# Keys and values of a decoder's second attention moved up against the last batch of the retention

## The chip, the cores and the metric

One core of a Trainium2 chip runs the whole decoder in one launch. The metric is the device time of that launch in microseconds (us). The engines are TensorE (PE; PEld is its weight load), VectorE (DVE), ScalarE (ACT), GpSimd (POOL) and SyncE (SP), whose queue issues all transfers (DMA). Each engine works through its own list in order; semaphores tie the lists together.

## The reference

Two decoder layers with a layer norm behind each part work on x of 8 batches x 100 tokens x 512 features, with a context of 8 x 722 x 512. Layer 0: a long convolution, an attention over the context, a low-rank feed-forward part. Layer 1: a retention, a second attention over the same context with a mask, and a feed-forward part of three products. The part around the change:

```python
q, k, v = proj(Wq), proj(Wk), proj(Wv)              # retention, 16 heads of 32
qk = einsum('bhtd,bhsd->bhts', rope(q), rope(k)) / sqrt(32) * decay
out = einsum('bhts,bhsd->bhtd', qk, v)
out = group_norm(out) * gn_weight + gn_bias          # per token and head
x = layernorm(x + out @ Wo)
q = (x @ Wq) * scale                                 # second attention
k, v = split(ctx @ Wkv)                              # needs no x
x = layernorm(x + softmax(mask(q @ k.T)) @ v @ Wproj + bproj)
```

## The kernel before

Every product is made of three matmuls (`three`, line 340 and after it) from a high and a low half of both operands: ScalarE rounds to the high half (`..._hi`), VectorE or GpSimd subtracts it for the low half (`..._lo`). So each weight block (128 x 1024) goes through SP (load into one of two `raw` buffers), ScalarE (`weights_hi`) and GpSimd (`split_lo`) or VectorE (`weights_lo`); `w_split` counts finished blocks, and SP loads a block when the one two before it has been split.

**Retention.** A loop over 8 batches (0 to 7), pipelined by hand: `retention_pe`, `retention_act`, `retention_dve` and `retention_pool` each hold one step of their engine's list. In step b TensorE multiplies the decayed scores of batch b by its values in four groups (`weighted`), computes the values and scores of batch b+1, turns the group norm of batch b-1 (transposes into `psJ`) and multiplies it by Wo (into `psT`, upper half). VectorE multiplies the scores by `decay`, splits them, takes group sums, and makes the row norm (`norm`, `norm_apply`) of batch b-2. ScalarE rounds, and applies the group norm's weight and bias. GpSimd squares the deviations and takes the roots (`groot`, and `root` for the row norms). SP moves the queries of each batch into blocks (`query_blocks`), and after the last one loads the context, the bias row and then wk, wv, wq, wo of the second attention.

**Between retention and attention** the lists are written out without a loop. TensorE, after step 7: transposes of x for batches 0 to 5; step 8 without a current batch (the group norm of batch 7 turned, 20 matmuls on the identity, `keep_running`, and batch 7's output); 18 more such matmuls; the first key group of batch 0 in two halves (`keys(1, 0, 0, i)`); the transposes of batches 6 and 7; the six value blocks (`values(1, 0, j)`); eight queries (`query`), two halves of four; two further keys; then the attention's own loop. A query waits until its bank's last result was taken, a value block likewise.

**Queues behind that.** ScalarE and VectorE follow the same order. GpSimd: the end of the retention with the splits of wk, wv, wq, then `pads(5)`, three fills of ones (lines 594 to 597), then the split of wo. SP: loads of wq, the first keys out, loads of wo, and then

```python
sp.wait_ge(A.pads, 8)
attention_loads(1)     # keys_in(1,0,0), keys_in(1,0,1), queries_out of 0..3, ...
```

The query results go out of two buffers (`qst`): `query_hi` of query u (from the third on) waits until the one two before it has left for DRAM, and only then its bank comes free.

**Memory.** wk and wv of the attention lie on the retention's turned queries and keys; wq on the retention's Wo; the context's halves `cT` on its query blocks `qbd`, its values `vb` and outputs `r_o`, `r_oT`; the attention's values `vv` on `decay`, the probabilities and the group norm's tiles (value blocks 0 to 2 on the first two, 3 to 5 reach the group norm's); its key tile `kS` on the retention's weights.

Of the kernel before, what the change touches and what calls it, by code (L numbers as in the profile page):

```python
# [64 lines left out]
EARLY = NB - 2  # L65
# [11 lines left out]
def decoder_kernel(nc, d):  # L77
# [20 lines left out]
    with ctx:  # L98
# [106 lines left out]
        vb = pair("vb", [T, D])  # L205
        r_o, r_oT = at("r_o", [P, C, T], fp32), pair("r_oT", [P, C, T])
# [13 lines left out]
        qs = pair("qs", [P, C, T])  # L220

# [333 lines left out]
        def _(pool):  # L555
# [162 lines left out]

            def retention_pool(b, prev=True, before=True, after=True):
                if prev:  # L720
                    wait_apart(pool, R.g_dev, b)
                    nc.gpsimd.tensor_tensor(gsq[:, :], gd[:, :], gd[:, :], ALU.mult).then_inc(R.g_sq, 1)
                    wait_apart(pool, R.g_sum2, b)
                    nc.gpsimd.tensor_scalar(geps[:, :], gsum2[:, :], 1.0 / HD, EPS, ALU.mult, ALU.add)\
                      .then_inc(R.g_eps, 1)
                    wait_apart(pool, R.g_eps, b)
                    nc.gpsimd.tensor_tensor(groot[:, :], geps[:, :], mhalf[0:T, :], ALU.pow).then_inc(R.g_root, 1)
# [48 lines left out]
        def _(act):  # L776
# [55 lines left out]
            def values_hi(L, b, j):  # L832
                B = b + NB * L
                act.wait_ge(A.v_mm, NKC * B + j + 1)
                if j == 0:
# [3 lines left out]
                                     v_bank[j][0:n, 0:D].rearrange("p (r e c) -> p r e c", e=2, c=HD), ACT.Copy)\  # L839
# [234 lines left out]
            def retention_act(b, cur=True, prev=True, after=True, ahead=True):  # L1074
                if cur:
                    probs_hi(b, 0)
                    probs_hi(b, 1)
                if after:
                    operands_hi(b + 1)
                if cur:  # L1080
                    probs_hi(b, 2)
                    probs_hi(b, 3)
                if prev:
                    act.wait_ge(R.to_mm, b)
                    wait(act, R.o_lo, b - 1)
                    for c in range(C):
                        last = nc.scalar.activation(r_o[:, c, :], psJ[:, c * T:(c + 1) * T], ACT.Identity,
                                                    bias=col("gnb", c), scale=col("gnw", c))
                    last.then_inc(R.o_affine, 1)
                    act.wait_ge(R.o_affine, b)  # L1090
                    nc.scalar.activation(r_oT.hi[:, :, :], r_o[:, :, :], ACT.Copy).then_inc(R.o_hi, 1)
# [20 lines left out]
            retention_act(NB - 1, after=False)  # L1112
# [4 lines left out]
            for c in range(C):  # L1117
# [12 lines left out]
            for j in range(NKC):  # L1130
                values_hi(1, 0, j)
            for u in range(2 * C):
                query_hi(1, u)
            for i in range(2):
# [85 lines left out]
        def _(dve):  # L1220
# [45 lines left out]
            def values_lo(L, b, j):  # L1266
# [3 lines left out]
                                        v_bank[j][0:n, 0:D].rearrange("p (r e c) -> p r e c", e=2, c=HD),  # L1270
# [332 lines left out]
            def retention_dve(b, cur=True, prev=True, before=True, after=True):  # L1603
# [13 lines left out]
                if cur:  # L1617
                    decayed(0)
                    decayed(1)
                if after:  # L1620
                    queries_part_lo(b + 1)
                if cur:
                    p_lo(0)
                    p_lo(1)
                if prev:
                    dve.wait_ge(R.g_sq, b)
                    nc.vector.tensor_reduce(gsum2[:, :], heads(gsq[:, :]), AX.X, ALU.add).then_inc(R.g_sum2, 1)
                if cur:
                    decayed(2)
                if cur:  # L1630
                    decayed(3)
                if before:
                    norm(LN_RET + b - 2, b - 2, None, psT[0:T, KA:KA + D], x_res[:, b - 2, :])
                if cur:
                    p_lo(2)
                if prev:
                    dve.wait_ge(R.g_root, b)
                    nc.vector.tensor_tensor(heads(gd[:, :]), heads(gd[:, :]), spread(groot), ALU.mult)\
                      .then_inc(R.g_norm, 1)
                if cur:  # L1640
                    p_lo(3)
                if before:
                    norm_apply(LN_RET + b - 2, 0, y[:, 0, :], b - 2)
                if prev and not cur:
                    for n in range(EARLY):
                        transposed_lo(LN_RET + n, n)
                    context_lo(1, 0)
                if prev:
                    dve.wait_ge(R.o_hi, b)
                    nc.vector.tensor_tensor(r_oT.lo[:, :, :], r_o[:, :, :], r_oT.hi[:, :, :], ALU.subtract)\  # L1650
                      .then_inc(R.o_lo, 1)
                if cur:
                    dve.wait_ge(R.pv_mm, C * b + C)
                    nc.vector.tensor_reduce(gsum[:, :], heads(psO[0:T, 0:D]), AX.X, ALU.add).then_inc(R.g_sum, 1)
                    dve.wait_ge(R.g_sum, b + 1)
                    nc.vector.tensor_scalar(gneg[:, :], gsum[:, :], -1.0 / HD, None, ALU.mult).then_inc(R.g_mean, 1)
                    dve.wait_ge(R.g_mean, b + 1)
                    nc.vector.tensor_tensor(heads(gd[:, :]), heads(psO[0:T, 0:D]), spread(gneg), ALU.add)\
                      .then_inc(R.g_dev, 1)
# [10 lines left out]
            retention_dve(NB, cur=False, after=False)  # L1670
            dve.wait_ge(ln_in, LN_RET + NB)
            for c in range(1, C):
                context_lo(1, c)
            retention_dve(NB + 1, cur=False, prev=False, after=False)

            for i in range(2):
                keys_lo(1, 0, 0, i)
            for b in range(EARLY, NB):
                transposed_lo(LN_RET + b, b)
            for j in range(NKC):  # L1680
                values_lo(1, 0, j)
            for u in range(2 * C):
                query_lo(1, u)
            for i in range(2):
# [635 lines left out]
```

## Time and profile before

| | us |
|---|---|
| median of 3 runs | 2248.8 |
| lowest, highest run | 2246.24, 2252.46 |
| span of the profiled execution | 2235.7 |
| TensorE busy | 2087.0 (93%) |
| VectorE, ScalarE, GpSimd busy | 1024.8, 952.4, 788.5 |

The span runs from the first to the last instruction of one execution; the launch around it is in the median and not in the span. Rows below give a start on the span's axis and a length. Brackets at a row's end give the idle time of the engine ahead of it and what ended it. `x2` is two like instructions in a row. Lines of the profile are those of the listing above. Matmuls overlap, so from one to the next is less than the length of one.

### The profile page before, as it was taken

The page shows a single profiled execution, that of the slowest core. Times are in us where ns is not written, and L with a number is a line of the kernel's source. Part 1 is how long each engine was busy: PE and PEld are TensorE (multiplying, and loading weights), DVE is VectorE, ACT ScalarE, POOL GpSimd, SP SyncE. Part 2 cuts the span into 40 slices and gives each one's busy share as a digit, 9 for nine tenths or more (in the row PEclk, how much of TensorE's full clock was granted, in tenths as well). Part 3 has the DMA queues.
Part 4 walks back from the last instruction along what each step waited for, and adds up shares of the span by engine and source line. Part 5 has one row for each costly group of instructions (what it writes and reads, how often), then busy time and mean ns, then how long its engine had stood idle before and what let it go on. Part 6 is the DMA issues. An engine that isn't in the chain of part 4 may idle for free.

```text
span 2235.7 us, 36685 instructions
## 1 busy us (share of the span) xinstructions
PE 2087.0 (93%) x12648; PEld 1926.7 (86%) x12648; DVE 1024.8 (46%) x1683; ACT 952.4 (43%) x1663; POOL 788.5 (35%) x637
## 2 busy tenths in 40 slices
PE   4899999999789897899999999899999999999997
PEld 4788888888677776888888888799999999999987
DVE  7566676666663584366666666555200003000032
ACT  2356565556652443356655555522222224111141
POOL 0434333333556445134433323332222323222244
PEclk9999999999889998999999999899999999999999
DMA  5465655545411122556555554211111111211123
GB/s 171 133 162 151 161 139 145 149 134 147 118 41 34 30 75 74 168 149 166 155 148 138 158 141 120 82 58 65 57 60 62 59 63 57 65 57 57 65 75 96
DMA packets 140378, 233.86 MB, mean 105 GB/s; under 512 B 49240, under 2 KB 93528, under 8 KB 140184
## 3 DMA queue, kind: packets, MB, share of 16 engines
q1 hardware_dynamic: 140312, 232.99, 36.1%
q8 instruction: 40, 0.66, 0.1%
q14 instruction: 26, 0.21, 0.0%
HBM read 174.12 MB, written 55.53 MB: 103 GB/s over the span
## 4 chain that ended last, share of the span: by engine, by line
PE 76%; DVE 8%; ACT 4%; POOL 4%; issue 3%; DMA 3%; SPq 1%; DVEq 0%; POOLq 0%; ACTq 0%
PE psS L340 14%; PE psS L342 14%; PE psS L341 14%; PE psO L1849 5%; PE psJ L340 4%; PE psJ L341 3%; PE psJ L342 3%; PE psS L1808 3%; PE psT L340 2%; PE psT L1835 2%; PE psT L341 2%; PE psT L342 2%; PE psS L1835 2%; DVE psS L1282 1%; PE psO L340 1%
## 5 line engine op out<-in xcount | busy, mean ns | idle before, releaser
L761 POOL TENSOR_TENSOR fw_lo<-raw,fw_hi 128x1024 fp32r<-128x1024 f32 x96 | 235.2, 2450 | 540.7 <-ACT fw_hi L1067 540.6
L340 PE MATMUL psS<-hid_hi,fw_hi 128*128 128x400 f32 x1152 | 397.8, 345 | 3.5 <-DVE hid_lo L1731 2.9
L342 PE MATMUL psS<-hid_hi,fw_lo 128*128 128x400 f32 x1152 | 398.6, 346 | 0.0
L341 PE MATMUL psS<-hid_lo,fw_hi 128*128 128x400 f32 x1152 | 398.2, 346 | 0.0
L578 POOL TENSOR_TENSOR pT<-p,pT 128x600 fp32r<-128x600 f32 x128 | 188.8, 1475 | 529.3 <-ACT pT L860 527.9
L1282 DVE TENSOR_REDUCE psS<-psS 100x1 f32<-100x722 f32 x256 | 234.7, 917 | 152.4 <-PE psS L1808 152.0
L1731 DVE TENSOR_TENSOR hid_lo<-h_act,hid_hi 128x800 fp32r<-128x800 f32 x32 | 40.8, 1341 | 528.1 <-ACT hid_hi L1178 528.1
L340 PEld LDWEIGHTS psS<-hid_hi,fw_hi 128*128 128x128 f32 x1152 | 216.9, 188 | 7.3 <-DVE hid_lo L1731 5.1
L342 PEld LDWEIGHTS psS<-hid_hi,fw_lo 128*128 128x128 f32 x1152 | 218.2, 189 | 0.0
L340 PE MATMUL psJ<-cT_hi,wk_hi 128*128 128x362 f32 (+1 forms) x512 | 182.0, 356 | 37.8 <-DVE cT_lo L1276 15.4
L341 PEld LDWEIGHTS psS<-hid_lo,fw_hi 128*128 128x128 f32 x1152 | 216.9, 188 | 0.0
L1849 PE MATMUL psO<-pT,vv 128*96 128x200 f32 (+1 forms) x1536 | 190.1, 262 | 3.6 <-DVE heads_sum L1304 2.3
L1067 ACT ACTIVATE fw_hi<-raw 128x1024 fp32r<-128x1024 f32 x96 | 101.2, 1056 | 183.1 <-PE psS L342 183.0
L1849 PEld LDWEIGHTS psO<-pT,vv 128*96 128x96 f32 (+1 forms) x1536 | 163.9, 165 | 13.1 <-DVE pT L1288 2.7
L341 PE MATMUL psJ<-cT_lo,wk_hi 128*128 128x362 f32 (+1 forms) x512 | 170.7, 333 | 0.0
L342 PE MATMUL psJ<-cT_hi,wk_lo 128*128 128x362 f32 (+1 forms) x512 | 170.7, 333 | 0.0
L1808 PE MATMUL psS<-kS,qS 97*100 97x512 f32 (+1 forms) x512 | 142.0, 347 | 30.8 <-DVE psS L1282 14.8
L340 PEld LDWEIGHTS psJ<-cT_hi,wk_hi 128*128 128x128 f32 x512 | 99.2, 194 | 44.8 <-issue 15.8
L1808 PEld LDWEIGHTS psS<-kS,qS 97*100 97x100 f32 x512 | 76.4, 166 | 56.6 <-DVE psS L1282 24.8
L1288 DVE TENSOR_TENSOR pT<-psS,pT 128x600 fp32r<-128x600 f32 x128 | 99.2, 775 | 37.5 <-ACT psS L851 37.5
L1304 DVE TENSOR_REDUCE heads_sum<-psO 96x200 f32<-96x400 f32 x128 | 72.2, 564 | 95.7 <-PE psO L1849 94.5
L848 ACT ACTIVATE pT<-psS 128x600 fp32r<-128x600 f32 x128 | 86.1, 673 | 54.2 <-PE psS L1835 54.1
(340 smaller groups left out, 4448.1 us busy)
## 6 DMA issues: line engine op xcount, KB each, us to landing
kS<-k_parts SPq DMA_DIRECT2D x384, 180.5 KB
raw<-ffn_dram SPq DMA_DIRECT2D x96, 512.0 KB, 3.6
k_parts<-kst SPq DMA_DIRECT2D x64, 362.0 KB, 3.3
k_parts<-kst SPq DMA_DIRECT2D x64, 360.0 KB, 3.0
ctx_raw<-ctxT_dram SPq DMA_DIRECT2D x32, 361.0 KB, 3.9
qS<-q_parts SPq DMA_DIRECT2D x192, 50.0 KB, 2.6
q_parts<-qst SPq DMA_DIRECT2D x16, 400.0 KB, 2.5
ctx_late<-ctxT_dram SPq DMA_DIRECT2D x14, 362.0 KB, 4.7
```

The costliest lines, as they stand in the source:

```text
L340: nc.tensor.matmul(out, st[0], mv_[0], start=first, stop=False)
L341: nc.tensor.matmul(out, st[0], mv_[1], start=False, stop=False)
L342: return nc.tensor.matmul(out, st[1], mv_[0], start=False, stop=last)
L578: nc.gpsimd.tensor_tensor(pT[:, h % 4, :, T:2 * T], p[:, t % 2, :].rearrange("p (k t) -> p k t", k=NKC), pT[:, h % 4, :, 0:T], ALU.subtrac ...
L761: nc.gpsimd.tensor_tensor(fw.lo[:, e, :], raw[:, e, :], fw.hi[:, e, :], ALU.subtract)\
L848: nc.scalar.activation(pT[:, h % 4, :, 0:T].rearrange("p (i k) t -> p i k t", i=2), st_view[0].rearrange("p i (k t) -> p i k t", k=HK), AC ...
L1067: nc.scalar.activation(fw.hi[:, e, :], raw[:, e, :], ACT.Copy).then_inc(w_hi, 1)
L1282: nc.vector.tensor_reduce(nraw[:, h % 2:h % 2 + 1], psS[0][0:T, 0:KEYS], AX.X, ALU.max, negate=True)\
L1288: nc.vector.tensor_tensor(pT[:, h % 4, :, T:2 * T].rearrange("p (i k) t -> p i k t", i=2), st_view[h % 2].rearrange("p i (k t) -> p i k t" ...
L1808: mm = nc.tensor.matmul(psS[0][0:T, k0:k0 + kn], qS[0:SROWS, h, :], kS[0:SROWS, g % 2, j, k0:k0 + kn], start=True, stop=True)
L1835: mm = nc.tensor.matmul(st_bank[h % 2][0:n, k0:k0 + T], kS[0:TROWS, g % 2, j, KC * k:KC * k + n], qS[0:TROWS, h, :], start=True, stop=True)
L1849: mm = nc.tensor.matmul(psO[0:STACK, 2 * T * e:2 * T * (e + 1)], vv[0:n, k, t, 2 * HD * e:2 * HD * e + STACK], pT[0:n, h % 4, k, :], start ...
```

## The change

The memory: `vb`, `r_o` and `r_oT` move from the region of `cT` to the one behind `kst`, on the retention's weights, so that the context may be split into `cT` while they live. Step 8 and the empty step 9 of the four retention functions are taken apart into small functions (`groups_turned`, `retention_output`, `group_affine`, `deviation_squares`, `group_roots`, `square_sums`, `group_norm`, `retention_output_lo`) and placed by hand among keys and values. Both runs of `keep_running` at the end go. wk's low halves move from GpSimd to VectorE, into step 7. The transposes of x take two banks in turn in place of four, and value block 3 of the first batch takes another bank. SP's list does not change.

```diff
 # memory, banks
-        vb = pair("vb", [T, D])
-        r_o, r_oT = at("r_o", [P, C, T], fp32), pair("r_oT", [P, C, T])
+        top[0] = conv_at
+        vb = pair("vb", [T, D])
+        r_o, r_oT = at("r_o", [P, C, T], fp32), pair("r_oT", [P, C, T])
-            return bank4[n % 4][:, 0:C * T]
+            return bank4[2 * (n % 2)][:, 0:C * T]
 # GpSimd, after step NB - 1
-            retention_pool(NB, after=False)
-            for i in range(2):
-                split_lo("wk1", i, wk)
-            retention_pool(NB + 1, prev=False, after=False)
-            for i in range(2):
-                split_lo("wv1", i, wv)
+            pool.wait_ge(w_split, BLOCKS["wv1"])
+            split_lo("wv1", 0, wv)
+            deviation_squares(NB)
+            split_lo("wv1", 1, wv)
+            root(LN_RET + NB - 2, 0)
+            group_roots(NB)
+            root(LN_RET + NB - 1, 0)
+            pool.wait_ge(ln_x, LN_RET + NB)
             for i in range(2):
                 split_lo("wq1", i, wqo)
             pool.wait_ge(ln_in, LN_RET + NB)
             pool.wait_ge(w_split, BLOCKS["wq1"] + 2)
             pads(5)
 # ScalarE, in step NB - 1 ahead of the group norm's affine step
+                if not after:
+                    act.wait_ge(R.s_mm, C * NB)
+                    for c in range(C):
+                        context_hi(1, c)
 # ScalarE, list
             retention_act(NB - 2, ahead=False)
+            act.wait_ge(R.q_low, NB)
+            act.wait_ge(R.k_ready, NB)
+            for i in range(2):
+                weights_hi("wk1", i, wk)
             retention_act(NB - 1, after=False)
-            for b in range(EARLY):
-                transposed_hi(LN_RET + b, b)
-            for i in range(2):
-                weights_hi("wk1", i, wk)
-            for c in range(C):
-                context_hi(1, c)
-            retention_act(NB, cur=False, after=False)
             for i in range(2):
                 weights_hi("wv1", i, wv)
             for i in range(2):
                 keys_hi(1, 0, 0, i)
-            for b in range(EARLY, NB):
+                for b in (2 * i, 2 * i + 1):
+                    transposed_hi(LN_RET + b, b)
+            values_hi(1, 0, 0)
+            values_hi(1, 0, 1)
+            group_affine(NB)
+            values_hi(1, 0, 2)
+            for b in (4, 5):
                 transposed_hi(LN_RET + b, b)
+            act.wait_ge(ln_in, LN_RET + NB)
             for i in range(2):
                 weights_hi("wq1", i, wqo)
...
 # VectorE, in step NB - 1
+                if not after:
+                    for i in range(2):
+                        weights_lo("wk1", i, wk)
                 if prev:
+                    retention_output_lo(b)
+                if not after:
+                    for c in range(C):
+                        context_lo(1, c)
 # VectorE, list after step NB - 1
+            keys_lo(1, 0, 0, 0)
+            square_sums(NB)
+            retention_norm(NB - 2)
+            for b in (0, 1):
+                transposed_lo(LN_RET + b, b)
+            keys_lo(1, 0, 0, 1)
+            norm_apply(LN_RET + NB - 2, 0, y[:, 0, :], NB - 2)
+            for b in (2, 3):
+                transposed_lo(LN_RET + b, b)
+            values_lo(1, 0, 0)
+            group_norm(NB)
+            values_lo(1, 0, 1)
+            retention_output_lo(NB)
+            values_lo(1, 0, 2)
+            for b in (4, 5):
+                transposed_lo(LN_RET + b, b)
+            retention_norm(NB - 1)
+            norm_apply(LN_RET + NB - 1, 0, y[:, 0, :], NB - 1)
+            for j in range(3, NKC):
+                values_lo(1, 0, j)
...
 # TensorE, list after step NB - 1
-            for b in range(EARLY):
-                transpose_x(LN_RET + b, b)
-            retention_pe(NB, cur=False, after=False)
-            keep_running(psO, 18)
             for i in range(2):
                 keys(1, 0, 0, i, weights="wk1")
-            for b in range(EARLY, NB):
-                transpose_x(LN_RET + b, b)
-            pe.wait_ge(tx_lo, LN_RET + NB)
+                for b in (2 * i, 2 * i + 1):
+                    transpose_x(LN_RET + b, b)
             pe.wait_ge(w_split, BLOCKS["wv1"] + 2)
-            for j in range(NKC):
+            values(1, 0, 0)
+            values(1, 0, 1)
+            pe.wait_ge(A.k_lo, 8 * NB + 2)
+            groups_turned(NB)
+            values(1, 0, 2)
+            for b in (4, 5):
+                transpose_x(LN_RET + b, b)
+            retention_output(NB)
+            for j in range(3, NKC):
                 values(1, 0, j)
-            pe.wait_ge(A.v_lo, NKC * (NB + 1))
+            transpose_x(LN_RET + 6, 6)
             pe.wait_ge(w_split, BLOCKS["wq1"] + 2)
             for u in range(2 * C):
+                if u % C == 0:
+                    pe.wait_ge(tx_lo, LN_RET + NB // 2 * (1 + u // C))
+                if u < 2:
+                    pe.wait_ge(A.v_lo, NKC * (NB + 1) - 1 + u)
                 query(1, wqo, u)
+                if u == 1:
+                    transpose_x(LN_RET + 7, 7)
```

## Rows read from the trace of the kernel before

**Rows 1.** Chain that ended last, in order of time: start, us, what.

```profile
922.63 0.48 ACT kst L830
```

**Rows 2.** Stretches: length, busy PE, PEld, DVE, ACT, POOL; clock, DMA share, GB/s.

```profile
874.20:878.60 4.40, 0.00 (x0) 0.00 (x0) 4.40 (x2) 0.47 (x1) 3.67 (x2) 1.00 0.35 119
878.60:882.40 3.80, 3.75 (x14) 3.68 (x15) 0.00 (x0) 0.00 (x0) 0.00 (x0) 0.55 0.65 234
...
902.90:920.60 17.70, 17.70 (x97) 17.70 (x98) 3.45 (x6) 3.03 (x6) 0.00 (x0) 1.00 0.40 141
```

**Rows 3.** In order of time (start, us): output taken, applied; first query.

```profile
851.66 0.69 DVE L1492 TENSOR_TENSOR y<-psT,x_res 100x512 f32<-100x512 f32 x1 [2.16 <-PE psT L342]
...
854.63 0.55 DVE L1237 TENSOR_SCALAR x_res<-y,mv,rstd 100x512 f32<-100x512 f32 x1 [0.76 <-POOL rstd L605]
...
902.89 0.45 PE L340 MATMUL psS<-xT_hi,wqo_hi 128*128 128x400 f32 x1 [1.40 <-DVE vv L1269]
```

**Rows 4.** In order of time: ScalarE's probabilities and weights; SP's load of wk.

```profile
835.69 1.02 ACT L1062 ACTIVATE pb_hi<-p_raw 100x400 fp32r<-100x400 f32 x2 [2.77 <-DVE p_raw L1608]
...
857.81 1.99 ACT L788 ACTIVATE wk_hi<-raw 128x1024 fp32r<-128x1024 f32 x2
...
831.13 0.81 SPq L360 DMA_DIRECT2D raw<-wk_dram  x2
```

**Rows 5.** DMA issues, KB each, median us to landing: first wk, then both.

```profile
raw<-wk_dram SPq DMA_DIRECT2D x1, 512.0 KB, 8.1
...
raw<-wk_dram SPq DMA_DIRECT2D x2, 512.0 KB, 8.5
```

**Rows 6.** In order of time: TensorE, batch 7 and the output behind.

```profile
836.89 0.26 PE L340 MATMUL psO<-vb_hi,pb_hi 100*100 100x32 f32 x1 [0.49 <-DVE pb_lo L1614]
...
843.21 0.33 PE L340 MATMUL psO<-vb_hi,pb_hi 100*100 100x32 f32 x1
...
845.04 0.33 PE L342 MATMUL psO<-vb_hi,pb_lo 100*100 100x32 f32 x1
846.19 0.75 PE L340 MATMUL psT<-rqo_hi,r_oT_hi 128*100 128x512 f32 x1 [0.82 <-DVE r_oT_lo L1650]
```

**Rows 7.** One line's instructions (L1401): ns min/median/max, first and last start.

```profile
L1401 DVE TENSOR_TENSOR wk_lo<-raw,wk_hi x2: 1226/1226/1226, 6.7 to 7.9; 128x1024 fp32r<-128x1024 f32 x2
```

**Rows 8.** In order of time: VectorE, output's low half, context's low halves.

```profile
845.56 0.58 DVE L1650 TENSOR_TENSOR r_oT_lo<-r_o,r_oT_hi 128x400 fp32r<-128x400 f32 x1 [2.62 <-ACT r_oT_hi L1091]
...
869.00 1.73 DVE L1276 TENSOR_TENSOR cT_lo<-ctx_more,cT_hi 128x722 fp32r<-128x722 f32 x2
```

**Rows 9.** In order of time: GpSimd's root, its split of wq, its last fill.

```profile
849.88 2.91 POOL L727 TENSOR_TENSOR groot<-geps,mhalf 100x16 f32<-100x16 f32 x1
...
884.74 4.82 POOL L561 TENSOR_TENSOR wqo_lo<-raw,wqo_hi 128x1024 fp32r<-128x1024 f32 x2 [6.87 <-ACT wqo_hi L788]
...
895.99 1.43 POOL L597 MEMSET qS<- 3x1600 f32 x1
```

**Rows 10.** In order of time: first key, its taker, first value.

```profile
871.91 0.41 PE L340 MATMUL psJ<-cT_hi,wk_hi 128*128 128x362 f32 x1
...
874.21 0.47 ACT L830 ACTIVATE kst<-psJ 128x362 fp32r<-128x362 f32 x1 [5.05 <-PE psJ L342]
...
884.50 0.51 PE L340 MATMUL psS<-wv_hi,cT_hi 128*128 128x512 f32 x1 [1.37 <-DVE xT_lo L1243]
```

**Rows 11.** In order of time: SP's first keys and queries, ScalarE's first query.

```profile
897.45 1.28 SPq L398 DMA_DIRECT2D kS<-k_parts  x3
...
900.98 0.64 SPq L402 DMA_DIRECT2D kS<-mask_bias  x1
906.53 6.93 SPq L410 DMA_DIRECT2D q_parts<-qst  x4
...
905.39 0.50 ACT L819 ACTIVATE qst<-psS 128x400 fp32r<-128x400 f32 x1 [3.27 <-PE psS L342]
```

**Rows 12.** DMA issues in 906 to 907.5: KB, median us to landing.

```profile
q_parts<-qst SPq DMA_DIRECT2D x1, 400.0 KB, 2.5
```

More of the change, by code:

```diff
@@ L64 @@
 MASKED = -1e38
-EARLY = NB - 2
 LOWEST = -3e38
@@ L1601, in retention_values_lo, with square_sums, group_norm, retention_output_lo @@
                 nc.vector.tensor_tensor(vb.lo[:, :], psT[0:T, 0:D], vb.hi[:, :], ALU.subtract).then_inc(R.v_lo, 1)
[L1603 removed]
+            def square_sums(b):
+                dve.wait_ge(R.g_sq, b)
+                nc.vector.tensor_reduce(gsum2[:, :], heads(gsq[:, :]), AX.X, ALU.add).then_inc(R.g_sum2, 1)
+            def group_norm(b):
+                dve.wait_ge(R.g_root, b)
+                nc.vector.tensor_tensor(heads(gd[:, :]), heads(gd[:, :]), spread(groot), ALU.mult)\
+                  .then_inc(R.g_norm, 1)
+            def retention_output_lo(b):
+                dve.wait_ge(R.o_hi, b)
+                nc.vector.tensor_tensor(r_oT.lo[:, :, :], r_o[:, :, :], r_oT.hi[:, :, :], ALU.subtract)\
+                  .then_inc(R.o_lo, 1)
+            def retention_dve(b, prev=True, before=True, after=True):
                 def decayed(g):
@@ L1640, in retention_dve @@
-                if cur:
-                    p_lo(3)
+                    group_norm(b)
+                p_lo(3)
                 if before:
                     norm_apply(LN_RET + b - 2, 0, y[:, 0, :], b - 2)
[L1644 to L1647, printed above, removed]
+                if not after:
+                    for i in range(2):
+                        weights_lo("wk1", i, wk)
@@ L2070, in retention_scores, with groups_turned, retention_output, retention_pe @@
                           (qbd.hi[:, g, :, :], qbd.lo[:, g, :, :]), True, True).then_inc(R.s_mm, 1)
-            def retention_pe(b, cur=True, prev=True, after=True):
+            def groups_turned(b):
+                pe.wait_ge(R.g_norm, b)
+                for c in range(C):
+                    mm = nc.tensor.transpose(psJ[:, c * T:(c + 1) * T], gd[:, c * P:(c + 1) * P], ident[0:T, 0:T])
+                mm.then_inc(R.to_mm, 1)
+            def retention_output(b):
+                pe.wait_ge(R.o_lo, b)
+                wait(pe, ln_y, LN_RET - NB + b - 1)
+                for c in range(C):
+                    mm = three(psT[0:T, KA:KA + D], (r_oT.hi[:, c, :], r_oT.lo[:, c, :]),
+                               (rqo.hi[:, c, :], rqo.lo[:, c, :]), c == 0, c == C - 1)
+                mm.then_inc(ln_in, 1)
+            def retention_pe(b, prev=True, after=True):
                 def weighted(g):
@@ L2084, in weighted @@
                     mm.then_inc(R.pv_mm, 1)
-                if cur:
-                    weighted(0)
-                    if after:
-                        retention_values(b + 1, (0, 1))
-                    weighted(1)
-                    if after:
-                        retention_values(b + 1, (2, 3))
-                    weighted(2)
-                if prev:
-                    pe.wait_ge(R.g_norm, b)
-                    for c in range(C):
-                        mm = nc.tensor.transpose(psJ[:, c * T:(c + 1) * T], gd[:, c * P:(c + 1) * P], ident[0:T, 0:T])
-                    mm.then_inc(R.to_mm, 1)
-                if cur:
-                    weighted(3)
+                weighted(0)
+                if after:
+                    retention_values(b + 1, (0, 1))
+                weighted(1)
+                if after:
+                    retention_values(b + 1, (2, 3))
+                weighted(2)
+                if prev:
+                    groups_turned(b)
+                weighted(3)
                 if after:
                     retention_scores(b + 1)
-                if not cur:
-                    keep_running(psO, 20)
                 if prev:
-                    pe.wait_ge(R.o_lo, b)
-                    wait(pe, ln_y, LN_RET - NB + b - 1)
-                    for c in range(C):
-                        mm = three(psT[0:T, KA:KA + D], (r_oT.hi[:, c, :], r_oT.lo[:, c, :]),
-                                   (rqo.hi[:, c, :], rqo.lo[:, c, :]), c == 0, c == C - 1)
-                    mm.then_inc(ln_in, 1)
+                    retention_output(b)
             pe.wait_ge(R.sin, R_UNITS)
```

124 lines of the change are left out of this document (59 added, 65 removed).

## The prediction

> **What bounds the kernel now.** I read the chain of waits first. After the retention it runs through TensorE up to the last query of the second attention and then at 922.63 us to ScalarE for that attention's second group of keys [rows 1]; from there every batch follows the one before. TensorE has no idle time in 902.9 to 920.6 [rows 2], so the end moves one for one with the end of the eighth query, 920.6 us. Next I read the stretches: in 874.2 to 878.6 TensorE does nothing, and the stretch behind it has a mean clock of 0.55, mostly 1.2 instead of 2.4 GHz [rows 2]. Then each engine's order of time in 830 to 920. The change works on this stretch alone: from the output of batch 6, finished at 851.6 when VectorE takes it [rows 3], to the first query at 902.89 [rows 3] are 51.3 us, in which TensorE needs some 28 for what the queries need.
>
> **The change, part by part.** I follow TensorE from batch 7 to the eighth query, first as the diff orders it and then with the waits on the other queues. Times are on the axis of the profile.
>
> **1. Keys' weights ahead of batch 7 on ScalarE.** ScalarE now rounds the two blocks of wk before the first probabilities of batch 7, which it took at 835.69 [rows 4]. The blocks are issued from 831.13 on SP's queue [rows 4], behind the context, and take 8.1 us and (twice the median 8.5 less 8.1) 8.9 us to land [rows 5]: 839.2 and 840.4 to 840.5. SP's order is not changed, so they come no sooner. Two conversions take 1.99 us together [rows 4]; the second starts at its landing, so they end at 841.5. Queued behind them is the whole of batch 7: probabilities at 841.5, 5.8 us late. TensorE, which got the low halves at 836.89 [rows 6], gets them at 842.7 and idles over 6 us. This price is on the path.
>
> **2. Batch 7 on a slow clock.** With 4.4 us of idle time the trace shows 1.2 GHz behind it [rows 2]; in batch 7 before, too, twelve small products took 1.83 us from first to last start, 2.0 in all [rows 6], and the output 846.19 to 851.66, 5.4 us [rows 3, 6], the slow rate both. I take the slow rate for the whole of batch 7: three groups of products 842.7 to 848.8, the transposes of batch 6 to 849.8, ScalarE's affine step 850.3 (after four context conversions that fill its idle time), VectorE's low half to 852.9. VectorE's two new splits of wk, 1.23 us each [rows 7], lie in its 2.62 us of idle time ahead of that low half [rows 8] and cost nothing; without that cover they would cost 2.4. Output of batch 6: 852.95 to 858.4, 6.8 us later than before. VectorE's four context splits, 0.87 each [rows 8], end at 856.4; beside POOL's split of wv they may take up to 2.4 longer, the length of one split [rows 9], which ends with TensorE's output and so still costs nothing. Batch 7's deviations, which follow them on VectorE, come at 857.3 to 859.
>
> **3. Keys, values and group norm interleaved.** From 858.4 TensorE has: keys twice at 2.3 us [rows 10] with about 1.5 lost to the wait on the first half's low part and on the transposed inputs, four inputs' transposes at 0.4 (an estimate: four products of 100 columns against the twelve of 512 in a block of values, and the start), three blocks of values. Six blocks ran from 884.50 to 902.89, less 1.4 of idle 17.0, 2.83 each [rows 3, 10]; three are 8.5. With the turned groups 0.4, two more transposes 0.8 and the output of batch 7, 2.95 at the fast rate, the sum is 4.0 + 1.5 + 1.6 + 8.5 + 0.4 + 0.8 + 2.9 = 19.6: output done at 878.0. The group norm that stood bare before is covered here: its longest step, POOL's root of 2.91 [rows 9], is queued behind the split of wv and the row norm of batch 6, starts near 865.4 and gives the norm on VectorE at 870.5; TensorE asks for it at 871.1, after the second block of values. The two runs of filler matmuls go for nothing. TensorE then does the other three values (8.5) and a transpose: ready for the first query at 886.9, where before it was 902.89. That is **16 us** earlier.
>
> **4. POOL and SP behind it.** POOL is now told to wait for the row norm of batch 7 before it splits wq. From an output's end to that norm's end took 851.66 to 855.18, 3.55 us [rows 3], so 881.5. Two splits, 4.82 [rows 9]: 886.4, just in time for the query. But behind them on POOL stand the three fills of ones (from the end of the splits, 889.56, to 897.42, 7.86 us) [rows 9], and on SP everything of the attention waits for the last fill: before, SP went on at 897.45, 0.03 us after it, and spent until 901.62 on the first keys [rows 11]. SP was free 4.9 us before the first query's result was ready to go at 906.53 [rows 11], so nobody saw it: the fills had run beside sixteen microseconds of values. Now only three blocks of values stand between that output and the queries. Fills end at 894.25, keys issued at 898.5; the first query's result has been ready since 890.5. **So the wait turns over, from TensorE to POOL's and SP's queues.**
>
> Two results fit into the query buffer, the third needs the first to have left. SP sends it at 898.5; it lands after 2.5 us [rows 12], and from ScalarE's conversion to SP's issue are 1.14 us (905.39 to 906.53) [rows 11]; so the low half is there, and the fifth query starts, at 898.5 + 2.7 + 1.2 = 902.4. TensorE finished the fourth at about 896, an idle time of over 6 us. At 2.4 GHz a query takes 17.7 / 8 = 2.2 us [rows 2]: eighth query at 902.4 + 8.8 = 911.2, or 9.4 us earlier than before. After the 4.4 us of idle time before, TensorE worked through the next 3.8 us at a mean clock of 0.55 [rows 2], and the keys there took 3.75 [rows 2] in place of 2.3 [rows 10]; I charge the fifth query 4.0 in place of 2.2: eighth at 913.0, **7.6 us earlier**. The fills, the splits and SP's issues have the same lengths as before, so I vary only the clock: full, 9.4; slow for two queries, 5.8.
>
> The Trainium skill (TensorE: Matmul & The Clock Gate, section "HAM oscillation — how this bites in real kernels") says that a kernel whose TensorE idles between bursts of matmuls starts each burst cold. It speaks against this change, which makes two such gaps; by it the gain is the 7.6 or less, without it the 9.4, and the stretch behind 874.2 agrees with it.
>
> **5. Moved tiles.** The retention's values and outputs lie in another region, with no new wait in batches 0 to 6. The instructions are the same, so I take 0; no row shows an effect of the place of a tile either way, and I allow 1 us to either side.
>
> **Sum.** The profiled execution has a span of 2235.7, so 2228.1 after. Outside it lie 2248.8 - 2235.7 = 13.1 us up to the median, not touched: 2248.8 - 7.6 = **2241.2 us**, -0.34%, close to the 0.3% (6.7 us) that a measurement of this kernel can tell from no change.
>
> **Rivals.**
> A. *Queues turn over, as above.* For it: SP's start 0.03 us after the last fill, and the waits in the code that the diff leaves as they are. 2239 to 2243.5 by the clock and half a microsecond here and there. Chance 0.50.
> B. *More of the 16 us is kept*, because batch 7 does not wait: if the weights landed by 836, everything behind it would come 6.8 us sooner, and the eighth query with it, a gain of 7.6 + 6.8 = 14.4: 2234.4; half of that wait gives 2238. Against it: the landing times [rows 5], and an unchanged SP. Chance 0.12 for 2233 to 2239.
> C. *Less is kept.* TensorE stays at 1.2 GHz for the keys behind batch 6's output (two groups at 3.75 in place of 2.3, 2.9 us) and for two queries (1.8): 7.6 - 4.7 gives 2245.9. For it: the output ahead of them took the slow 5.4 us before, too [rows 3, 6], and the new order has small waits between the transposes. Chance 0.26 for 2243.5 to 2248.5.
> D. *Slower.* The same mechanism held on through the values: from the output of batch 6 on, TensorE at half rate until the output of batch 7. Output at half rate costs 5.4 against 2.95, values 5.2 against 2.83, keys 3.75 against 2.3, transposes twice 0.4: 2.5 + 7.1 + 2.9 + 2.4 = 15 us, which POOL's chain passes on whole: 2256. It decides from 7.6 us of extra time on, that is when the clock has not risen by the first values. Against it: dense products raised it before (a mean of 0.55 behind 878.6, 1.00 in 902.9 to 920.6) [rows 2]. Chance 0.08.
> E. *The change does not do what it says*: no key or value product runs inside batch 7, only after its last output, and if the row norm of batch 7 waited on VectorE for POOL's root the fills would end where they did, at 897.4; 2248. Chance 0.04.
>
> **How the numbers follow.** The likeliest is A, 2241.2. A, two thirds of B and most of C lie in 2236 to 2248, together about 0.8; the bounds of part 4 (5.8 to 9.4) and part 5 (1) lie inside. Faster by over 0.3% needs 6.7 us: the better five sixths of A (0.42) and B (0.12): 0.54. Slower by over 0.3%: D, 0.08. The rest, 0.38, within 0.3%.
>
> **What would show it.** ScalarE's first probabilities of batch 7 at 841.5 behind two conversions of wk that wait for DMA (part 1). The output of batch 6 ending near 858.4 at 1.2 GHz (2). First query near 887 and no idle time on TensorE over 1 us from 861 to there (3). SP's first keys right after the last fill near 894, the first query result issued near 898.5 though ready at 890, and a hole on TensorE behind the fourth query (4). The forecast is wrong if the first query result goes out as soon as it is ready (then B), or if the clock is low beside the values (D).

## The result

| | before | after | after, again |
|---|---|---|---|
| median, us | 2245.26 (16 runs) | 2238.11 (16 runs) | 2239.82 (12 runs) |
| lowest, highest run | 2238.72, 2261.15 | 2230.99, 2243.36 | 2232.2, 2244.04 |
| ratio to before, 95% interval | | 0.996 [0.9943, 0.9978] | 0.9965 [0.9943, 0.9986] |
| span of the profiled execution | 2235.7 | 2235.5 | 2238.4 |

The change makes the kernel a little faster: 7.15 us by the medians, 5 to 13 us by the interval. The two spans hardly differ, though the execution with 2235.5 us is of the faster kernel. One pair of executions does not settle so little, since stretches that the change does not touch are not equally long in them. Besides, the traced execution of before is a short one for its kernel: in every run whose span is on record the time is 1.8 to 3.0 us more than the span, so its 2235.7 us stand for some 2238 us, below all sixteen runs, while the traced execution of after took 2237.34 us, close to its median. What is set beside the trace of before in the following rests on that one execution.

Some 250 us upstream of the change, TensorE happened to run slowly for longer in the profiled execution of after. Columns are length; busy PE, PEld, DVE, ACT, POOL; clock; DMA share; GB/s. Before:

```profile
580.00:590.00 10.00, 8.06 (x66) 6.73 (x64) 5.28 (x12) 8.26 (x14) 6.82 (x5) 0.94 0.18 54
```

After:

```profile
580.00:590.00 10.00, 9.66 (x49) 8.43 (x48) 5.63 (x11) 4.14 (x8) 3.92 (x3) 0.50 0.16 52
```

So I compare by marks inside the stage. Mark 1 is VectorE's group sum in the next-to-last step of the retention, mark 2 ScalarE's key behind the eighth query, mark 3 VectorE's first row maximum of the attention's second batch. In order of time, before:

```profile
752.51 0.69 DVE L1654 TENSOR_REDUCE gsum<-psO 100x16 f32<-100x512 f32 x1 [2.29 <-PE psO L342]
...
824.16 0.68 DVE L1627 TENSOR_REDUCE gsum<-gsq 100x16 f32<-100x512 f32 x1
...
922.63 0.47 ACT L830 ACTIVATE kst<-psJ 128x362 fp32r<-128x362 f32 x1 [0.40 <-PE psJ L342]
...
984.58 0.91 DVE L1282 TENSOR_REDUCE psS<-psS 100x1 f32<-100x722 f32 x1
```

After:

```profile
755.73 0.69 DVE L1683 TENSOR_REDUCE gsum<-psO 100x16 f32<-100x512 f32 x1 [2.30 <-PE psO L347]
...
827.37 0.68 DVE L1630 TENSOR_REDUCE gsum<-gsq 100x16 f32<-100x512 f32 x1
...
918.27 0.47 ACT L843 ACTIVATE kst<-psJ 128x362 fp32r<-128x362 f32 x1 [1.47 <-PE psJ L347]
...
983.13 0.91 DVE L1307 TENSOR_REDUCE psS<-psS 100x1 f32<-100x722 f32 x1
```

At mark 1 after is 827.37 - 824.16 = **3.2 us** late, and was so at the first group sum already (755.73 against 752.51). Below, 3.2 is taken off every time of after that is set beside one of before. From mark 1 to 2 it takes 90.90 us in place of 98.47, 7.57 less. From 2 to 3 it takes 64.86 in place of 61.95, 2.91 more. So 4.7 us of the lead arrive at the second batch, against this execution of before; the rest is given back inside the attention's first batch. Below, the stretch from mark 1 to 2 is called way 1 to 2, that from mark 2 to 3 way 2 to 3.

**What the stage looks like now.** In order of time, SP, ScalarE, VectorE and TensorE of after, answering rows 3, 4, 6 and 8:

```profile
834.34 0.81 SPq L365 DMA_DIRECT2D raw<-wk_dram  x2
...
842.33 2.19 ACT L801 ACTIVATE wk_hi<-raw 128x1024 fp32r<-128x1024 f32 x2 [6.20 <-DMA raw<-wk_dram]
844.42 0.94 ACT L1075 ACTIVATE pb_hi<-p_raw 100x400 fp32r<-100x400 f32 x2
...
845.61 0.35 PE L345 MATMUL psO<-vb_hi,pb_hi 100*100 100x32 f32 x1 [5.97 <-DVE pb_lo L1653]
...
855.74 0.75 PE L345 MATMUL psT<-rqo_hi,r_oT_hi 128*100 128x512 f32 x1 [1.28 <-DVE r_oT_lo L1639]
...
880.51 0.69 DVE L1517 TENSOR_TENSOR y<-psT,x_res 100x512 f32<-100x512 f32 x1 [1.17 <-PE psT L347]
...
888.92 0.43 PE L345 MATMUL psS<-xT_hi,wqo_hi 128*128 128x400 f32 x1
```

ScalarE sits 6.20 us idle on the load of wk and only then takes batch 7's probabilities; TensorE waits 5.97 us with it. The first query starts at 888.92 - 3.2 = 885.7, 17.2 us earlier than before [rows 3]. Then GpSimd, SP, ScalarE and TensorE, answering rows 9 and 11:

```profile
883.74 4.80 POOL L566 TENSOR_TENSOR wqo_lo<-raw,wqo_hi 128x1024 fp32r<-128x1024 f32 x2 [0.66 <-DVE x_res L1262]
...
890.11 4.92 POOL L601 MEMSET kS<- 3x5776 f32 x1
894.97 1.43 POOL L602 MEMSET qS<- 3x1600 f32 x1
...
891.39 0.50 ACT L832 ACTIVATE qst<-psS 128x400 fp32r<-128x400 f32 x1 [1.57 <-PE psS L347]
...
896.42 1.28 SPq L403 DMA_DIRECT2D kS<-k_parts  x3
...
900.67 6.23 SPq L415 DMA_DIRECT2D q_parts<-qst  x4
...
904.31 0.50 ACT L832 ACTIVATE qst<-psS 128x400 fp32r<-128x400 f32 x1 [9.81 <-DMA q_parts<-qst]
...
905.57 0.67 PE L345 MATMUL psS<-xT_hi,wqo_hi 128*128 128x400 f32 x1 [7.25 <-DVE qst L1289]
```

SP starts 0.02 us after the last fill and issues the keys first. So the first query's result, taken at 891.39, goes out at 900.67, and ScalarE waits for that 9.81 us. TensorE stands 7.25 us behind the fourth query. The stretches of after, columns as in rows 2, show TensorE's hole and what the clock did behind it:

```profile
897.90:902.40 4.50, 0.41 (x3) 0.07 (x1) 0.00 (x0) 0.00 (x0) 0.00 (x0) 1.00 0.98 242
902.40:909.30 6.90, 3.73 (x11) 3.73 (x12) 1.15 (x2) 1.01 (x2) 0.00 (x0) 0.51 0.64 229
909.30:917.80 8.50, 8.50 (x49) 8.50 (x49) 2.30 (x4) 2.02 (x4) 0.00 (x0) 1.00 0.45 163
```

**Where the lead is given back.** The attention's first batch in stretches, before:

```profile
932.90:938.00 5.10, 5.10 (x29) 4.94 (x27) 2.93 (x6) 2.56 (x4) 2.82 (x2) 0.67 0.89 193
938.00:948.00 10.00, 9.82 (x78) 9.31 (x77) 7.06 (x13) 6.20 (x12) 2.95 (x2) 1.00 0.77 211
948.00:957.00 9.00, 6.53 (x54) 5.78 (x54) 5.32 (x10) 6.96 (x15) 5.57 (x5) 1.00 0.90 240
957.00:984.00 27.00, 26.84 (x194) 24.68 (x193) 13.83 (x27) 14.54 (x29) 12.56 (x13) 1.00 0.69 181
```

After:

```profile
928.00:943.00 15.00, 14.67 (x113) 13.93 (x113) 10.52 (x19) 9.87 (x19) 6.33 (x4) 1.00 0.73 192
943.00:946.80 3.80, 1.18 (x9) 0.96 (x8) 0.94 (x2) 2.22 (x5) 2.64 (x3) 1.00 0.98 274
946.80:957.20 10.40, 10.19 (x45) 8.94 (x46) 4.64 (x8) 6.15 (x13) 5.65 (x6) 0.51 0.83 210
957.20:983.00 25.80, 25.80 (x186) 23.98 (x186) 13.40 (x26) 12.85 (x25) 10.24 (x10) 1.00 0.60 166
```

Before, TensorE was slow for 5.1 us early in the batch (0.67); its two waits for the keys, which come through DRAM, took about 1 us each, and the clock stayed at 1.00. After, it runs at 2.4 GHz up to 943, is ahead of the keys, has work for 1.18 of the next 3.8 us, and then does 10.4 us at 1.2 GHz. The order of time shows what it waits for. Before:

```profile
949.87 0.57 PE L1808 MATMUL psS<-kS,qS 97*100 97x512 f32 x2 [0.96 <-DMA kS<-mask_bias]
...
955.00 0.57 PE L1808 MATMUL psS<-kS,qS 97*100 97x512 f32 x2 [1.08 <-DMA kS<-mask_bias]
```

After:

```profile
945.25 0.57 PE L1852 MATMUL psS<-kS,qS 97*100 97x512 f32 x2 [2.23 <-DMA kS<-mask_bias]
```

It is not the slow stretch early in the batch that spared before the longer wait. A second execution of the changed kernel (after, again) has the same slow stretch, waits 1.50 us for keys, and then runs at a mean clock of 0.52 from 946.0 to 956.5 (a stretch, then order of time):

```profile
928.20:933.30 5.10, 5.10 (x27) 4.80 (x26) 3.17 (x6) 2.39 (x5) 2.63 (x2) 0.67 0.82 178
...
945.52 0.57 PE L1852 MATMUL psS<-kS,qS 97*100 97x512 f32 x2 [1.50 <-DMA kS<-mask_bias]
```

Of the ten executions traced for this document, the clock falls behind a wait for keys in seven. It holds in three, that of before and two of kernels with filler matmuls at this place. Whether it holds in other executions of before is not shown.

### The profile page after: what moved, and what is told of

Read it like the earlier page. It is cut to its first block, busy times and chain, and to the rows that moved or that the text cites. A ratio compares the mean times of both kernels' runs of the same rounds, so it can differ in the third digit from the quotient of the medians.

```text
span 2235.5 us, 36540 instructions
## 1 busy us (share of the span) xinstructions
PE 2088.5 (93%) x12572; PEld 1928.2 (86%) x12572; DVE 1023.2 (46%) x1685; ACT 952.3 (43%) x1663; POOL 783.4 (35%) x635
## 4 chain that ended last, share of the span: by engine, by line
PE 77%; DVE 8%; ACT 4%; POOL 4%; issue 3%; DMA 2%; SPq 1%; DVEq 0%; POOLq 0%; ACTq 0%
PE psS L345 14%; PE psS L347 13%; PE psS L346 13%; PE psO L1893 5%; PE psJ L345 4%; PE psJ L346 3%; PE psJ L347 3%; PE psS L1852 3%; PE psT L1879 3%; PE psT L345 2%; PE psS L1879 2%; PE psT L346 2%; PE psT L347 2%; DVE psS L1307 1%; PE psO L345 1%
## 5 line engine op out<-in xcount | busy, mean ns | idle before, releaser
L1893 PE MATMUL psO<-pT,vv 128*96 128x200 f32 (+1 forms) x1536 | 195.4, 268 | 2.6 <-DVE heads_sum L1329 1.5
L1893 PEld LDWEIGHTS psO<-pT,vv 128*96 128x96 f32 (+1 forms) x1536 | 169.2, 170 | 11.9 <-DVE pT L1313 2.0
```

Of the source, the lines that this page charges most:

```text
L1893: mm = nc.tensor.matmul(psO[0:STACK, 2 * T * e:2 * T * (e + 1)], vv[0:n, k, t, 2 * HD * e:2 * HD * e + STACK], pT[0:n, h % 4, k, :], start ...
```

## The experiments

All are edits of the changed kernel. Times from the traces are the two ways of above, in us: way 1 to 2 goes from the end of the retention to the key behind the eighth query, way 2 to 3 is the attention's first batch. Each ratio is to runs of before taken beside it.

| kernel | 1 to 2 | 2 to 3 | ratio to before, 95% interval |
|---|---|---|---|
| before | 98.47 | 61.95 | |
| after | 90.90 | 64.86 | 0.996 [0.9943, 0.9978] |
| after, again | 91.20 | 65.04 | 0.9965 [0.9943, 0.9986] |
| wk late | 84.68 | 66.90 | 0.992 [0.9894, 0.9946] |
| fills first | 94.48 | 65.49 | 0.9975 [0.9951, 1.0] |
| wq on VectorE | 85.42 | 66.65 | 0.9939 [0.9912, 0.9967] |
| wk late, wq on VectorE | 79.87 | 65.67 | 0.9906 [0.9876, 0.9936] |
| hole filled | 89.02 | 65.36 | 0.9945 [0.9922, 0.9968] |
| keys filled | 91.54 | 62.50 | 0.9968 [0.9947, 0.9989] |
| both edits, filled | 80.31 | 62.48 | 0.992 [0.9888, 0.9952] |

Behind mark 3 these ten executions take 1250.9 to 1256.6 us, though no edit changes anything there; that spread of 5.7 us is why a single span says little here. The two executions of the changed kernel agree to 0.3 us in both ways.

The three executions with the shortest remainder, under 1252 us, are of before, keys filled, and both edits, filled: the same three whose clock holds in the first batch. Executions that were short elsewhere too are thus set beside ordinary ones in way 2 to 3. In line with that, every ratio in the table says more than the marks: 0.996 is 9.0 us where the marks have 4.7, and for wk late it is 18 us against 8.8.

**The changed kernel again** (no edit):

> The changed kernel once more, for a second profile and for a ratio on the chip of the next three. Measured from VectorE's first scores of batch 7 (835.10 us before, 838.29 after) ScalarE took the first key behind the queries 87.5 us later before and 80.0 us later after, a gain of 7.5. Theory (the lead of the eighth query passes whole to the end): ratio to the kernel before near 0.9965, and the lead of 7.5 stands. Rival (a part is given back in the attention's first batch, where TensorE waits for transfers and its clock falls): a lead of 7.5 there again, but only 3 to 5 behind the first batch, as in the first profile of after.

The same again, in time and in both ways: against the trace of before the lead is 7.3 us at mark 2 and 4.2 at mark 3, which is what the rival had.

**wk late.** ScalarE rounds wk behind batch 7's probabilities, not ahead of them:

```diff
 # retention_act(7)
-    weights_hi("wk1", 0..1)
     probs_hi(b, 0) ... probs_hi(b, 3)
+    weights_hi("wk1", 0..1)
     context_hi(1, 0..3)
```

> One part undone: ScalarE rounds wk behind batch 7's last probabilities, ahead of the context, in place of ahead of the first. Theory (the wait for the weights' landing stands whole on the path, 6.8 us at the output of batch 6): batch 7's first probabilities come 0.6 us behind the first scores as before the change (6.1 in after), the output of batch 6 ends some 5.6 us sooner (6.8 less 1.2 that the two conversions now cost behind the last probabilities), and so do the fills, the queries and the end: ratio 0.994. Rival (the wait lies beside other work, or what comes sooner is given back in the attention's first batch): the ratio of after, 0.996 to 0.997, within 2 us.

Way 1 to 2 is 6.2 to 6.5 us shorter, the ratio 0.992. TensorE gets batch 7's probabilities without the wait (order of time):

```profile
839.23 0.26 PE L345 MATMUL psO<-vb_hi,pb_hi 100*100 100x32 f32 x1 [0.47 <-DVE pb_lo L1653]
```

The wait for wk's landing was on the path with nearly its whole length. Of it, some 2 us go in way 2 to 3.

**Fills first.** GpSimd's three fills of ones ahead of its two splits of wq:

```diff
 # pool
+    pool.wait_ge(ln_in, LN_RET + NB); pads(5)
     split_lo("wq1", 0..1)
-    pool.wait_ge(ln_in, LN_RET + NB); pads(5)
```

> Only the order on GpSimd: the three fills of ones ahead of the two splits of wq. Theory (the fills and SP's first keys behind them hold the query results): fills end 7.9 us behind the output of batch 7 and no longer 16, the first query starts 4 us later than in after, since its weights are split behind the fills, and the eighth ends 4.4 us sooner than in after, without a hole behind the fourth. Ratio 0.9945. Rival (the first query's start is what counts): 4 us slower than after, ratio 0.998.

The gain of 4.4 us did not come: way 1 to 2 is 3.3 to 3.6 us longer, the ratio 0.9975, near the rival's 0.998. The fills end at 890.50, on the axis of after 891.6 and so 4.8 us sooner, but nothing goes out sooner. GpSimd, TensorE and SP of this kernel:

```profile
889.07 1.43 POOL L602 MEMSET qS<- 3x1600 f32 x1
890.57 4.63 POOL L566 TENSOR_TENSOR wqo_lo<-raw,wqo_hi 128x1024 fp32r<-128x1024 f32 x2
...
895.26 0.70 PE L345 MATMUL psS<-xT_hi,wqo_hi 128*128 128x400 f32 x1 [6.55 <-POOL wqo_lo L566]
...
892.94 2.63 SPq L365 DMA_DIRECT2D raw<-wo_dram  x2
895.75 1.28 SPq L403 DMA_DIRECT2D kS<-k_parts  x3
...
900.41 9.17 SPq L415 DMA_DIRECT2D q_parts<-qst  x4
```

Two things on the way had stood behind the splits. The first query needs them, and TensorE now idles 6.55 us ahead of it. And on SP the loads of wo stand ahead of the keys; they need the buffers that the splits read, so the keys wait for the splits too. GpSimd has 12.7 us of splits and fills, and both halves are wanted at the same time; turning them over gains nothing.

**wq on VectorE.** The splits of wq go to VectorE behind its row norm of batch 7, and GpSimd fills right behind the last output:

```diff
 # pool
-    pool.wait_ge(ln_x, LN_RET + NB); split_lo("wq1", 0..1)
     pool.wait_ge(ln_in, LN_RET + NB); pads(5)
 # vector, behind norm_apply(LN_RET + 7, ...)
+    weights_lo("wq1", 0..1)
```

> The splits of wq go to VectorE, behind the row norm of batch 7, and GpSimd fills right behind the output of batch 7. Theory: the first query starts as in after, its result goes out at once, no hole behind the fourth; the eighth query ends 8.4 us sooner than in after: ratio 0.9925. Rival (given back in the attention's first batch, bound by transfers): the eighth query 8 us sooner, but the end at most 3 us sooner than after, ratio 0.9955.

Way 1 to 2 is 5.5 to 5.8 us shorter where 8.4 were expected; the interval of the ratio, 0.9939, holds both the 0.9925 of the theory and the 0.9955 of the rival. The two splits take VectorE 2.34 us, GpSimd 4.80:

```profile
887.90 2.34 DVE L1423 TENSOR_TENSOR wqo_lo<-raw,wqo_hi 128x1024 fp32r<-128x1024 f32 x2
```

The result of the first query, taken at 894.67, still goes out behind the keys, at 899.73, and TensorE still has a hole behind the fourth query, 2.38 us long:

```profile
903.98 0.67 PE L345 MATMUL psS<-xT_hi,wqo_hi 128*128 128x400 f32 x1 [2.38 <-DVE qst L1286]
```

The first query comes no sooner here (its result is taken at 894.67 - 3.58 = 891.1 on the axis of after, 891.39 there), and the way is shorter all the same. Together with the experiment before, this shows that in the changed kernel the queues of GpSimd and SP, and not TensorE's reaching the queries, set when the first result leaves.

**Both edits**, wk late and wq on VectorE:

> The changed kernel with both edits at once: wk rounded behind batch 7's last probabilities (6.2 us sooner at the second attention's first row maximum when done alone) and wq split on VectorE with the fills right behind the last output (5.5 us sooner alone). Theory: the first edit shortens batch 7, the second the way from its output to the queries, which are different places on one path, so the leads add: the first row maximum about 11.7 us sooner than in the changed kernel, and, less the 2 us more that the attention's first batch takes when it begins early, a ratio to the kernel before of 0.990 (0.9965 less 9.7/2240 would be 0.9922 less its first batch's share; the two ratios alone, 0.992 and 0.9939, multiplied over 0.9965 give 0.9895). Rival: the attention's first batch is paced by transfers of keys that do not come sooner, and swallows a second lead; then 0.992, that of the first edit alone.

Way 1 to 2 is 11.0 to 11.3 us shorter than in the changed kernel; the two alone give 6.2 to 6.5 and 5.5 to 5.8, 11.7 to 12.3 together. So nearly all of both leads adds, and the two waits are apart. The ratio 0.9906 is the 0.990 that was expected; at 2224.99 us (median of 6 runs) this kernel is faster than before and after.

**Hole filled.** 26 products of the identity behind the fourth query:

```diff
     query(1, wqo, u)
+    if u == 3:
+        keep_running(psO, 26)
```

> The changed kernel with 26 products of the identity (no result is read) behind the fourth query, in the stretch of 898 to 904 us where TensorE waits for the first query's result to leave. Theory (the idle time brings the clock down and costs 1.8 us on the fifth query): clock 1.00 in the fifth and sixth query instead of 0.57 to 0.58, the group of keys behind the queries 1.8 us sooner, ratio 0.9957. Rival (the clock there is set by something else, or the 1.8 us are lost in the wait for the keys in the attention's first batch): 0.9965 as the changed kernel itself.

Way 1 to 2 is 1.9 to 2.2 us shorter. The fifth query and those behind it run at the full rate (stretches of this kernel, filling, then the queries of 902.4 to 909.3 above, 2.3 us later on this axis):

```profile
900.20:904.70 4.50, 4.50 (x42) 4.50 (x42) 0.00 (x0) 0.00 (x0) 0.00 (x0) 1.00 1.01 233
904.70:911.60 6.90, 5.32 (x35) 5.16 (x34) 1.72 (x3) 1.51 (x3) 0.00 (x0) 1.00 0.62 223
```

The clock's share of the hole is 2 us; the wait for the first result to leave stays. The times (0.9945) agree with it and can't tell 2 us.

**Keys filled.** Ten products of the identity where TensorE waits for keys in the first batch:

```diff
 # attention, batch 0 of the second attention
+    if t in (3, 4): ten matmuls of ident into psO[:, 400:512]
     scores(b, 2 * t + 2)
```

> The changed kernel with ten products of the identity (no result is read) ahead of the scores of the ninth and of the eleventh head in the second attention's first batch, where TensorE waits for keys to land. Theory (the changed kernel gives 3 us back in this batch because TensorE idles at 943.0 to 945.2 and then runs at 1.2 GHz until 957): clock 1.00 through 946 to 957, the first batch 57.5 us long instead of 60.5 from its first row maximum to the next batch's, ratio 0.995. Rival (the keys' transfers set the pace of this batch, whatever TensorE's clock is): 60.5 us and 0.9965.

Way 2 to 3 falls to 62.50 us, 2.4 to 2.5 less (3 were expected), and the clock holds. Its stretch that answers to 943.0 to 957.2 of after:

```profile
938.00:942.00 4.00, 3.92 (x37) 3.72 (x34) 1.16 (x2) 2.39 (x6) 2.09 (x2) 1.00 0.99 268
942.00:952.50 10.50, 9.93 (x84) 9.54 (x84) 6.53 (x13) 7.67 (x16) 7.29 (x8) 1.00 0.82 219
```

TensorE does the same work there, with fillers that nobody reads added, and is done sooner. This agrees with the theory that what was given back is the slow clock behind the wait for keys, not the keys' transfers, which this kernel leaves as they were. It is not shown, though: before kept its clock here without fillers, and the traced execution is the shortest of the kernel's twelve (2229.54 us, the median is 2236.7) and has the shortest remainder of the ten. The ratio is the one the rival had, 0.9968 against 0.9965, and 2.4 us are 0.1%, below what the intervals tell.

**Both edits, filled**, with 20 products behind the fourth query and the ten of the keys:

> All edits together: wk late, wq on VectorE, 20 products of the identity behind the fourth query and ten ahead of the ninth and the eleventh head. Theory: the leads add, 0.9895 of the two edits less 1.8 us and 3 to 4.8 us for the clock, 0.987. Rival (transfers pace the first batch): 0.9905 to 0.992.

Way 2 to 3 is 62.48, 3.2 shorter than without fillers (65.67). Way 1 to 2 is 80.31, 0.4 longer: with both edits TensorE's hole was only 2.3 us, and twenty fillers are more than it holds. The median, 2225.15 us of 6 runs, is that of both edits without fillers, and the ratio, 0.992, is the rival's and not the expected 0.987. The traced execution is again the shortest of its runs (span 2217.6 us), so its 3.2 us count with the same reserve.

## Why the prediction was right, and where it was not

The forecast was 7.6 us, 2241.2 us in all; the medians differ by 7.15, with 2238.11 after. The level differs from the forecast mostly because before is 2245.26 in sixteen runs and 2248.8 in the three that I had. The 13.1 us that the sum put outside the span are not launch: in the runs on record time and span differ by 1.8 to 3.0 us, and the rest is that the traced execution was a short one. The forecast difference does not depend on it.

*Part 1, the wait for wk: right.* Probabilities forecast at 841.5; 844.42 - 3.2 = 841.2. Taking the wait away gave back 6.2 to 6.5 us, against 5.8 at the probabilities and 6.8 at the output.

*Part 2, batch 7 at half rate: right.* Forecast: output of batch 6 at 852.95; 855.74 - 3.2 = 852.5. One term goes a little further than told: with wk late the wait is gone, yet the clock falls there too (below).

*Part 3, interleaving: right, with two errors in the sum that cancel.* Batch 7's output done at 878.0; taken at 880.51 - 3.2 = 877.3. First query 886.9; 885.7. The sum of 19.6 has the keys with 4.0 where the text gives twice 2.3, and its terms add to 19.7; put right it is 20.3. From the first key product (860.98) to the taking of the output the trace has 19.5. The 1.5 for small waits was too high: the two that the trace shows ahead of the second key half and of the next transposes are 0.44 and 0.43 us.

*Part 4, the queues: right, and the main point.* Fills forecast to end at 894.25, the first result out at 898.5, the eighth query 7.6 us earlier with the fifth at half rate. Measured: fills end at 896.40 - 3.2 = 893.2, the result goes out at 897.5, the lead is 7.57. The slow clock behind the hole, charged with 1.8, is worth 1.9 to 2.2 by the filled hole. That the lead agrees to 0.03 us is partly luck: the first result left 1.0 us sooner than forecast, but it took 3.6 us to land and not 2.5, so the fifth query started at 905.57 - 3.2 = 902.4 as forecast.

The rule cited there, of the Trainium skill (TensorE: Matmul & The Clock Gate, "HAM oscillation — how this bites in real kernels"), agrees with the trace of after at a third place that I had not looked at, the wait for keys of 2.23 us with a clock of 0.51 behind it.

*Part 5, moved tiles: right.* From the first group sum to mark 1 it takes 71.65 us before and 71.64 after.

*The step that is not borne out is the first paragraph's*: that every batch follows the one before and "the end moves one for one with the end of the eighth query". The sum has no term for the attention's first batch. In both traces of the changed kernel this batch takes longer than in the trace of before, by 2.91 and 3.09 us, with 10 us at half rate behind a wait for keys. By the traces the lead is then 4.7 and 4.2 us in place of 7.6; with 4.7 the sum is 2244.1, inside the range given, and on the other side of 0.3%. One sign was in the trace of before: TensorE waited there for keys twice, 1 us each, and a longer wait can bring the clock down as well.

How much of this the mean over many executions has, stays open. The trace of before is of one of its shortest executions, and its clock held where it fell in all executions of the changed kernel without fillers there. If most executions of before lose the clock there too, the first batch gives little back, the paragraph holds, and the 7.15 us of the medians are the forecast come true. If not, their nearness to 7.6 is chance: the interval of the ratio misses 4.7 us by a hair (0.9979 against 0.9978) and has 7.6 near its middle; the second set of runs holds both. More traces of before would settle it.

*Rival A* is what happened up to the queries. *B* would have needed the weights early; the wk-late kernel shows what taking the wait away gives, 13.8 us at mark 2 and 8.8 at mark 3 against the trace of before. *C and D* fall: the clock is 1.00 from the first key to the fourth query, and behind the hole only the fifth query is slow, 4.0 us (905.57 to 909.57) as charged:

```profile
861.48:897.90 36.42, 35.54 (x190) 30.38 (x190) 17.06 (x32) 12.74 (x25) 20.55 (x13) 1.00 0.25 81
```

## What to carry to other kernels

When a step is moved forward past a queue, list every instruction that stands between it and the work that needs it, on each queue, and ask for each what it waits for; here one load ahead of the probabilities and three fills ahead of the first keys each cost some 6 us, and nearly all of it could be had back by another place in the list or another engine. A gain at one point is a gain at the end only if the next stage passes it on: look there for its short waits on transfers, since a longer one can be paid twice, once as idle time and once at 1.2 GHz. Before a small difference is read from two traces, place each traced execution among the times of its kernel's runs: here a short one stood for before. Where two items on one engine are both wanted first, turning them over gains nothing; take one of them elsewhere.

## What the hardware showed

**Half rate without a long wait.** In the kernel with wk late, TensorE has no idle time over 1.8 us around batch 7, and yet the output of batch 6 runs at half rate (products 0.43 us apart, 5 us in all):

```profile
843.28 0.26 PE L345 MATMUL psO<-vb_hi,pb_hi 100*100 100x32 f32 x1 [1.75 <-DVE pb_lo L1653]
...
849.36 0.75 PE L345 MATMUL psT<-rqo_hi,r_oT_hi 128*100 128x512 f32 x1 [1.74 <-DVE r_oT_lo L1639]
```

Behind many small products with short waits between them the clock fell as it did behind the long wait: the mean of 842 to 846 is 0.73, that of 846 to 850 is 0.50. The kernel before shows the same in its batch 7, behind waits of 0.49 and 1.75 us: 0.85 in 840 to 842, 0.50 in 842 to 846.

**VectorE beside GpSimd.** In after, two subtractions of one shape and place in the list, VectorE alone and beside GpSimd's split:

```profile
L1301 DVE TENSOR_TENSOR cT_lo<-ctx_raw,cT_hi x2: 903/904/905, 855.6 to 856.4; 128x722 fp32r<-128x722 f32 x2
L1301 DVE TENSOR_TENSOR cT_lo<-ctx_more,cT_hi x2: 904/2010/3115, 857.2 to 858.1; 128x722 fp32r<-128x722 f32 x2
```

One of the second pair takes 3.1 us in place of 0.9, while GpSimd splits wv:

```profile
857.51 2.90 POOL L566 TENSOR_TENSOR wv_lo<-raw,wv_hi 128x1024 fp32r<-128x1024 f32 x1 [6.45 <-ACT wv_hi L801]
```

The Trainium skill (SBUF — State Buffer, "SBUF: two separate sides") says that VectorE, in an instruction with two inputs from SBUF, and a GpSimd instruction that reads SBUF share a pair of ports as a lock, which whoever starts first holds for the whole instruction. The trace agrees: the first subtraction began at 857.2, ahead of the split, and is untouched; the second began at 858.1 inside the split and is longer by 2.2 us, about what was left of the split, which ended at 860.4.
